# Two stacked LSTM and feed-forward pairs on one core: set-up and end laid out anew, and VectorE's network operations placed anew

### What does this kernel compute?

```python
x = x + L0_ffn(lstm(x, cond, Wx0, Wh0, b0))   # routed spline network
x = x + L1_ffn(lstm(x, cond, Wx1, Wh1, b1))   # 64 small relu sums

def lstm_step(h, c, xw):                       # 128 times, one after the other
    i, f, o, g = split(xw + h @ Wh, 4)
    c = sigmoid(f) * c + sigmoid(i) * tanh(g)
    h = sigmoid(o) * tanh(c)

def L0_ffn(x):      # two scores by signatures, first cluster, then tile in it
    tile = route(x @ cluster_signs.T, x @ signatures.T)
    comp = tanh(gelu(x @ Wc1 + bc1) @ Wc2 + bc2)
    hh = relu(comp @ w1[tile] + b1[tile])
    y = x + (hh @ w2[tile] + b2[tile]) * directions[tile] * scale
    return layer_norm(y) * gamma + beta

def L1_ffn(x):
    s = x @ Win + bin
    g = sum_j relu(s * W1[:, j] + b1[:, j]) * W2[:, j] + b2
    return g @ Wout + bout
```

### What does the change do?

Six things at once. The places of VectorE's routing, spline and inner-sum operations move, and none is left at `(odd, 2)`; two of ScalarE's, the tanh of the scores and one relu, move with them. The output product of layer 1's network moves from half step 6 to 10, to columns of its own, and one input product of layer 0 from 10 to 6. In the set-up the signatures go first, the second layer's weights are split in two pieces and placed on, the tables are done two steps earlier, GpSimd adds beta to one chunk per step where it was two, and its sums over the signatures come earlier. Loads of x behind the first chunks are issued after the tables. At the end the last chunk's output is made in two parts, bias first, and the last step's rows are stored alone. The last step but one has a buffer of its own, filled before GpSimd's low part.

```diff
-ROUTE_AT = [(1, 1), (1, 2), (2, 0), (2, 1), (2, 2), (3, 0), (3, 1), (3, 2), (4, 0), (4, 1), (4, 2), (5, 0), (5, 1), (5, 2),
-            (6, 0), (6, 1), (7, 1)]
-SPLINE_AT = [(8, 1), (8, 2), (9, 0), (9, 1), (10, 1), (11, 1), (12, 1)]
+ROUTE_AT = [(0, 1), (0, 2), (1, 0), (1, 1), (2, 0), (2, 1), (2, 2), (3, 0), (3, 1), (4, 0), (4, 1), (4, 2), (5, 0), (6, 0),
+            (6, 1), (7, 0), (7, 0)]
+SPLINE_AT = [(8, 1), (8, 2), (9, 0), (9, 1), (10, 0), (11, 1), (12, 1)]
-INNER_AT = [(12, 2), (13, 1), (14, 1), (14, 2), (15, 1), (16, 1), (18, 1), (20, 1)]
-OUT_AT = (6, 2)
-FIRST_X_AT, L0_X_AT = [9, 10, 11, 12], [10, 12]
+INNER_AT = [(10, 1), (12, 2), (13, 1), (14, 2), (15, 1), (21, 1), (22, 2), (23, 1)]
+INNER_END_AT = [(10, 1), (12, 2), (13, 1), (14, 2), (15, 1), (18, 1), (20, 1), (21, 1)]
+OUT_AT, OUT_END_AT = (11, 0), (6, 2)
+FIRST_X_AT, L0_X_AT = [8, 9, 10, 11], [6, 12]
-FFN1_END_AT, FFN1_IN_AT = 6, [8, 9]
+FFN1_END_AT, FFN1_LAST_END_AT, FFN1_IN_AT = 10, 6, [8, 9]
-TANHS_AT, GELU_AT, S1_AT = (1, 0), (2, 1), (9, 0)
+TANHS_AT, GELU_AT, S1_AT = (0, 0), (2, 1), (9, 0)
-RELU_AT = [(10, 0), (11, 0), (12, 0), (14, 0), (15, 0), (16, 0), (18, 0), (19, 0)]
-BIAS0_AT, BIAS1_AT = [(6, 0), (8, 1)], [(4, 0), (5, 0)]
+RELU_AT = [(10, 0), (11, 0), (12, 0), (14, 0), (15, 0), (17, 0), (18, 0), (19, 0)]
+BIAS0_AT, BIAS1_AT = [(4, 0), (5, 0)], [(6, 0), (8, 1)]
-X_BETA_FROM = 4
+X_BETA_FROM = 5
+CSUM_AT = [3, 5]
...
 # GpSimd: beta onto x
-                if half % 2 == 1 and after == 1 and 0 <= step - X_BETA_FROM < CHUNKS // 2:
+                if half % 2 == 1 and after == 1 and X_BETA_FROM <= step < X_BETA_FROM + CHUNKS - 1:
-                    for n in range(2 * (step - X_BETA_FROM), 2 * (step - X_BETA_FROM) + 2):
+                    n0 = step - X_BETA_FROM
+                    for n in range(n0, n0 + 1 if n0 < CHUNKS - 2 else CHUNKS):
...
+                    if on_pool and t == STEPS - 2:
+                        last_bent(t)
                     if c.real:
                         low_part(l, c, step_)
-                    if on_pool:
+                    if on_pool and t < STEPS - 2:
                         last_bent(t)
...
 # TensorE: output product of layer 1's network
-                    pe.matmul(ps_d[:, 0:D], inner[:, :], wout2[:, :], start=True, stop=False, skip_group_check=True)
-                    pe.matmul(ps_d[:, 0:D], ones3[:, :], biasb[:, CH:], start=False, stop=True,
+                    pe.matmul(out_ps, ones3[:, :], biasb[:, CH:], start=True, stop=False, skip_group_check=True)
+                    pe.matmul(out_ps, inner[:, :], wout2[:, :], start=False, stop=True,
                               skip_group_check=True).then_inc(ffn1_ps_ready, 1)
...
+                        last_bias(outs_last[0])
+                        last_bias(outs_last[1])
+                        last_out(outs_last[0], STEPS - 1)
+                        last_out(outs_last[1], STEPS)
...
 # ScalarE: second layer's weights
-                if half == 13:
-                    act.wait_ge(l1_rest, 1)
-                    nc.scalar.activation(whb[1][:, 1], wh[1][:, :], ACT.Identity).then_inc(l1_scaled, 1)
+                if half in (14, 16):
+                    act.wait_ge(l1_rest, 2)
+                    at = slice(0, 2 * D) if half == 14 else slice(2 * D, 4 * D)
+                    nc.scalar.activation(whb[1][:, 1, at], wh[1][:, at], ACT.Identity).then_inc(l1_scaled, 1)
...
 # VectorE: second layer's weights, now behind lstm_cell
+            def second_weights(half):
+                at = slice(0, 2 * D) if half in (10, 30) else slice(2 * D, 4 * D)
+                if half in (10, 12):
+                    dve.wait_ge(l1_scaled, 4)
+                    nc.vector.tensor_tensor(wh[1][:, at], wh[1][:, at], whb[1][:, 0, at], ALU.subtract).then_inc(l1_rest, 1)
+                if half in (30, 32):
+                    dve.wait_ge(l1_scaled, 6)
+                    nc.vector.tensor_tensor(whb[1][:, 2, at], wh[1][:, at], whb[1][:, 1, at], ALU.subtract).then_inc(l1_w_ready, 1)
...
 # set_up(n): table work
-                if n == 8:
+                if n == 6:
                     dve.wait_ge(w_table, 160)
...
+            sp.wait_ge(o_ready, CHUNKS + 1)
+            sp.dma_start(out_dram[LAST][STEPS - 1:], o_last[TOK - B:, :]).then_inc(last_stored, 16)
```

More of the change, by code:

```diff
@@ L76 @@
 CLUSTER_AT, RSTD_AT = (4, 0), (10, 1)
-X_BETA_FROM = 4
+X_BETA_FROM = 5
+CSUM_AT = [3, 5]
+FIRST_BIAS_AT = [(3, 0), (6, 0)]
 def steps_at(places, half, which):
@@ L252, in build @@
         knots_last = sb("knots_last", [2 * M, HALF, B])
+        bent_six = sb("bent_six", [2 * M, HALF, B])
         bent_last = sb("bent_last", [2 * M, HALF, B])
@@ L255, in build @@
         inner_last = sb("inner_last", [2 * M, TOK])
+        o_last = sb("o_last", [TOK, D])
         o_tok = [sb(f"o_tok{p}", [TOK, D]) for p in range(2)]
@@ L263, in build @@
         ps_d = ps("ps_d", [128, 512])
-        turn_ps, h_tok_ps = ps_b[:, 0:128], ps_c[:, 256:256 + D]
+        turn_ps, h_tok_ps, out_ps = ps_b[:, 0:128], ps_c[:, 256:256 + D], ps_d[:, TOK:TOK + D]
+        outs_last = [ps_b[0:TOK - B, 0:D], ps_c[:, 0:D]]
         w_lstm0_x = sem("w_lstm0_x")
@@ L269, in build @@
         table_loaded = sem("table_loaded")
+        w_sig, w_norm = sem("w_sig"), sem("w_norm")
         w_bias0, w_bias, w_cond, w_table = sem("w_bias0"), sem("w_bias"), sem("w_cond"), sem("w_table")
         x_loaded = [sem(f"x_loaded{n}") for n in range(4)]
+        last_stored = sem("last_stored")
         out_stored = [sem(f"out_stored{p}") for p in range(2)]
@@ L345, in _ @@
             sp.dma_start(bias3[:, CH:], row("L1_ffn_bout").to_broadcast([3, D])).then_inc(w_bias, 16)
-            sp.dma_start(sig_raw[:, :], io["signatures_turned"]).then_inc(w_ffn0, 16)
+            sp.dma_start(sig_raw[:, :], io["signatures_turned"]).then_inc(w_sig, 16)
             sp.dma_start(score_w[:, SCORES:], io["L0_ffn_compress_w1"]).then_inc(w_ffn0, 16)
@@ L360, in _ @@
             sp.dma_start(x_t[:, 7:10], io["x_turned"][:, 7:10]).then_inc(x_t_loaded[3], 16)
-            for n in range(4):
-                sp.dma_start(x_beta[:, 4 * n:4 * n + 4], io["x_tokens"][:, 4 * n:4 * n + 4]).then_inc(x_loaded[n], 16)
+            sp.dma_start(beta[:, :], row("L0_ffn_norm_beta").to_broadcast([128, D])).then_inc(w_norm, 16)
+            sp.dma_start(gamma[:, :], row("L0_ffn_norm_gamma").to_broadcast([128, D])).then_inc(w_norm, 16)
+            sp.dma_start(x_beta[:, 0:4], io["x_tokens"][:, 0:4]).then_inc(x_loaded[0], 16)
             for half in range(2):
@@ L369, in _ @@
                 sp.dma_start(table[at, C_DIR:C_ALL], io["L0_ffn_directions"]).then_inc(w_table, 16)
+            for n in range(1, 4):
+                sp.dma_start(x_beta[:, 4 * n:4 * n + 4], io["x_tokens"][:, 4 * n:4 * n + 4]).then_inc(x_loaded[n], 16)
             sp.dma_start(x_t[:, 10:13], io["x_turned"][:, 10:13]).then_inc(x_t_loaded[4], 16)
@@ L388, in body @@
                 if c.real:
+                    rows = (STEPS - 1) * B if c.n == LAST else TOK
                     sp.wait_ge(o_ready, c.count(1, 1))
-                    sp.dma_start(out_dram[c.index()], o_tok[p][:, :]).then_inc(out_stored[p], 16)
+                    sp.dma_start(out_dram[c.index()][0:rows // B], o_tok[p][0:rows, :]).then_inc(out_stored[p], 16)
             run_rounds(sp, body)
+            sp.wait_ge(o_ready, CHUNKS + 1)
+            sp.dma_start(out_dram[LAST][STEPS - 1:], o_last[TOK - B:, :]).then_inc(last_stored, 16)
             for p in range(2):
                 sp.wait_ge(out_stored[p], 16 * CHUNKS // 2)
+            sp.wait_ge(last_stored, 16)
         @block.gpsimd
@@ L423, in fill @@
                 c = r - 1
-                if r.first and (half, after) in ((9, 1), (11, 1)):
+                if r.first and after == 1 and half in CSUM_AT:
                     tiles = sig_t[:, :].rearrange("d (c j) -> d c j", c=NC)
-                    if half == 9:
+                    if half == CSUM_AT[0]:
                         pool.wait_ge(sig_ready, 1)
-                    for j in range(1, 4) if half == 9 else range(4, TPC):
+                    for j in range(1, 4) if half == CSUM_AT[0] else range(4, TPC):
                         if j > 1:
@@ L466, in last_bent @@
                 pool.wait_ge(last_knots_ready, t + 1)
-                if t:
+                if 0 < t < STEPS - 2:
                     pool.wait_ge(last_sums_ready, t)
-                nc.gpsimd.tensor_tensor(bent_last[:, :, :], knots_last[:, :, :],
+                nc.gpsimd.tensor_tensor((bent_six if t == STEPS - 2 else bent_last)[:, :, :], knots_last[:, :, :],
                                         kb1[:, :].unsqueeze(2).to_broadcast([2 * M, HALF, B]), ALU.add).then_inc(last_bent_ready, 1)
@@ L517, in h_part @@
                 if l == 1 and c.first and s == 0:
-                    pe.wait_ge(l1_w_ready, 2)
+                    pe.wait_ge(l1_w_ready, 3)
                 if c.first and s == 0:
@@ L627, in fill @@
```

(89 more changed lines are left out.)

7 lines of the change are left out of this document (1 added, 6 removed).

### What did one profiled run look like?

The page is one execution under the profiler, slowest core; times in us unless marked ns, Lnnn a source line. Parts: engine busy times, 40 slices in busy tenths (PEclk is TensorE's granted clock), DMA queues, the critical chain, the costliest instruction groups (busy, mean ns, idle before and its releaser), DMA issues.

```text
span 324.5 us, 14743 instructions
## 1 busy us (share of the span) xinstructions
PE 284.4 (88%) x5727; PEld 252.4 (78%) x5727; DVE 263.5 (81%) x1681; ACT 206.6 (64%) x855; POOL 93.9 (29%) x371
## 2 busy tenths in 40 slices
PE   5876888999999999999999999999999998867542
PEld 5454677989898989898989898889899897745431
DVE  3658668788898889898989888888989898876484
ACT  3543545477777777776767676777777776654441
POOL 2164422223232323232323232323232323121341
PEclk9999996555555555555555555555555555555555
DMA  4720000000000000000000000000000000000000
GB/s 134 244 68 8 3 0 5 2 4 3 11 3 12 3 10 5 12 2 6 10 2 13 2 11 4 12 2 12 3 11 6 10 3 12 3 9 2 10 2 17
DMA packets 7826, 5.62 MB, mean 17 GB/s; under 512 B 3401, under 2 KB 6732, under 8 KB 7756
## 3 DMA queue, kind: packets, MB, share of 16 engines
q1 hardware_dynamic: 7468, 4.41, 4.8%
q10 hardware_dynamic: 288, 0.27, 0.2%
HBM read 3.62 MB, written 1.05 MB: 14 GB/s over the span
## 4 chain that ended last, share of the span: by engine, by line
PE 53%; DVE 29%; ACT 11%; issue 5%; DMA 1%; POOL 1%; POOLq 0%; DVEq 0%
PE pre L534 32%; PE pre L508 10%; DVE mixed L1014 6%; DVE h_high L1027 5%; DVE gates L1021 5%; ACT gates L776 4%; ACT cell_tanh L780 4%; DVE inner L1118 3%; PE ps_d L631 2%; PE ps_d L561 2%; PE ps_a L549 2%; DVE h_now L1032 2%; PE ps_c L567 2%; PE pre L592 1%; ACT relus L788 1%
## 5 line engine op out<-in xcount | busy, mean ns | idle before, releaser
L534 PEld LDWEIGHTS pre<-h_high,whb 128*128 128x128 bf16 x3048 | 113.7, 107 | 54.7 <-DVE h_high L1027 45.7
L534 PE MATMUL pre<-h_high,whb 128*128 128x16 f16 x3048 | 127.0, 177 | 27.1 <-DVE h_high L1027 24.2
L418 POOL TENSOR_TENSOR h_low<-h_now,h_high 128x16 f16<-128x16 f32 x256 | 58.4, 228 | 216.6 <-DVE h_now L1032 216.6
L534 PE MATMUL pre<-h_low,whb 128*128 128x16 f16 x2032 | 95.9, 176 | 0.6 <-POOL h_low L418 0.6
L780 ACT ACTIVATE cell_tanh<-gates 128x16 f32<-128x16 f32 x256 | 55.2, 216 | 58.0 <-DVE gates L1021 43.0
L776 ACT ACTIVATE gates<-pre 128x64 f32<-128x64 f32 x256 | 56.6, 221 | 44.7 <-PE pre L534 39.7
L508 PE MATMUL pre<-x_t,wx 128*128 128x128 f32 x200 | 74.5, 482 | 3.0 <-ACT pre L756 1.3
L534 PEld LDWEIGHTS pre<-h_low,whb 128*128 128x128 bf16 x2032 | 75.5, 105 | 1.3 <-POOL h_low L418 0.8
L1014 DVE SCALAR_TENSOR_TENSOR mixed<-gates 128x48 f32<-128x48 f32 x256 | 53.0, 207 | 24.5 <-ACT gates L776 19.5
L1027 DVE TENSOR_TENSOR h_high<-mixed,cell_tanh 128x16 f16<-128x16 f32 x256 | 44.7, 174 | 20.6 <-ACT cell_tanh L780 13.2
L788 ACT ACTIVATE relus<-s,kb,kw 128x128 f32<-128x128 f32 x120 | 57.8, 482 | 0.0
(11 more groups left out here) (165 smaller groups left out, 304.0 us busy)
## 6 DMA issues: line engine op xcount, KB each, us to landing
x_beta<-in_x_tokens SPq DMA_DIRECT2D x4, 256.0 KB, 5.1
out_x<-o_tok SPq DMA_DIRECT2D x16, 64.0 KB
x_t<-in_x_turned SPq DMA_DIRECT2D x5, 192.0 KB, 2.9
wh<-in_L_cond_Wh SPq DMA_DIRECT2D x2, 256.0 KB, 3.3
wx<-in_L_cond_Wx ACTq DMA_DIRECT2D x1, 256.0 KB, 3.3
wx<-in_L_cond_Wx SPq DMA_DIRECT2D x1, 256.0 KB, 4.5
x_t<-in_x_turned SPq DMA_DIRECT2D x1, 64.0 KB, 2.9
beta<-in_L_ffn_norm_beta SPq DMA_DIRECT2D x1, 64.0 KB, 3.0
```

The source lines that it names most:

```text
L418: nc.gpsimd.tensor_tensor(h_low[l][p][:, now], h_now[l][:, :], h_high[l][p][:, now], ALU.subtract).then_inc(part_ready[l][1], 1)
L534: mm = pe.matmul(pre[l][p][:, q, s], whb[l][:, wp, g * D:(g + 1) * D], h_part_of(l, was, part, before), start=False, stop=True, skip_group ...
```

### How long did it take before?

| what | value |
|---|---|
| median of 3 runs | 326.23 us (326.19 to 326.31) |
| profiled execution, its own time | 326.31 us |
| its span in the trace | 324.5 us |
| busy over the span | PE 284.4, DVE 263.5, ACT 206.6, POOL 93.9 us |
| chain that ended last | PE 53%, DVE 29%, ACT 11%, issue 5% |
| 15 to 35 us (layer 0 and set-up) | PE 14.81, DVE 14.37, ACT 9.69, POOL 10.33 of 20 us, granted clock 1.00 |
| 35 to 55 us | PE 17.22, DVE 14.32, ACT 10.38, POOL 5.13 of 20 us, granted clock 0.89 |
| 155 to 215 us (both layers) | PE 58.38, DVE 53.58, ACT 43.81, POOL 17.16 of 60 us, granted clock 0.50 |
| 300 to 324.5 us (end) | PE 10.53, DVE 14.72, ACT 8.41, POOL 8.12 of 24.5 us |

### What was expected?

With both layers running, TensorE was taken as the limit; rounds 0 and 1 as a chain of latencies. From 326.2 us, 2.8 (rounds), 2.0 (set-up) and 0.8 (end) were taken off, giving 320.6 us, range 316.5 to 325.0.

### Did it help?

Run time went down by 0.72%.

| what | before | after |
|---|---|---|
| median | 326.27 us (326.19 to 326.48, 4 runs) | 323.72 us (323.65 to 324.17, 4 runs) |
| ratio, 95% interval | | 0.9928 (0.9916 to 0.9940) |
| span of the profiled execution | 324.5 us | 321.9 us |
| DVE busy / POOL busy | 263.5 / 93.9 us | 259.3 / 91.4 us |
| 155 to 215 us: PE, DVE busy of 60 us | 58.38, 53.58 us | 58.77, 52.32 us |

The account below looks back on a forecast made before the run.

Parts of the forecast that it names:

- The set-up: Rounds 0 and 1, a chain of latencies: spreading and halving operations should save about 2 us of 3.2 us too much.
- GpSimd's pairs of beta sums: Set-up, rounds 0 and 1: said to hold back the low part of h; no size of its own.
- The second reason: Set-up: large operations of VectorE and ScalarE stand in the way of the steps; no size of its own.
- The full rounds: Fourteen rounds: moving VectorE operations should give back about 0.2 us a round, 2.8 us in all.
- the reduction behind its state: Half step 3 of a round: holds VectorE for 0.13 us before the mix of half step 4 can start.
- The way to a slower kernel: Operations ahead of the cell or its tanh: 0.4 us longer a round, 5.6 us over 14 rounds, time 329.0 us.
- TensorE is the limit: Rounds with both layers: TensorE busy 58.38 of 60 us, the wait chain elsewhere only in short stretches.
- TensorE's idle share: Within a round of 16.83 us: worth about 0.45 us, part of it coming from VectorE.
- The end: Kernel's end: bias product off the path, VectorE no longer held by GpSimd, smaller last store; about 0.8 us together.
- The bias product: At the end: 0.31 us of bias product leaves the path, part of the 0.8 us.
- the new buffer: Last step but one: GpSimd's operation no longer holds VectorE, part of the end's 0.8 us.
- the small last store: At the end: the last store is an eighth of the size, part of the 0.8 us.

### Why the prediction came out wrong

**The set-up was forecast at 2 us and brought 2.8 us.** The forecast read the slow steps rightly: between steps 4 and 10 of layer 0 a step took 2.57 us in place of 2.03, and now it takes 2.04. Of its two reasons the first was wrong. It named GpSimd's pairs of beta sums, which were said to hold back the low part of h; with the pairs put back the kernel took 324.13 us, with 326.58 for the kernel before on that chip, so they are worth 0.1 us. In the kernel before, a pair ended at 19.50 us, and the next low part started at 20.16 us, when h was ready. Taking the pairs out of rounds 0 and 1 puts beta sums into round 2, which got 0.43 us longer for it. The second reason, large operations in the queues, is the one that held.

**The main cause of the measured gain is the new order of the set-up on VectorE, and with it of GpSimd's signature sums.** With only the table work two steps later the kernel took 325.21 beside 326.58 us, where the change as a whole brought 2.55 us: this part costs 1.2 us by the differences and 0.8 us by the start of round 2 in the traces. With the scores' weights, the subtraction for the second layer's weights and the signature sums late as well it took 326.50 us, beside 326.47 for the kernel before, and round 2 started another 1.51 us later. Not all of that was lost in the kernel before. 0.72 us arose in steps 5 and 6 of layer 0, in which the subtraction and the signature sums stand. The other 0.77 us arose where the routing, at its new place ahead of the state, waited 0.82 us for scores that came late, which the kernel before does not do. So the order carries about 0.8 + 0.7 = 1.5 us of the 2.9 us by which round 2 starts earlier. VectorE runs its queue in order: before, the table and routing operations kept a mix waiting for 0.96 us after its gates were ready. By the Trainium skill (PSUM — Partial Sum Buffer, section Engine vs sequencer instructions) the queues of ScalarE, VectorE and GpSimd are strict FIFO; the trace agrees with that 0.96 us. A second part is the bias of the first input products, which ScalarE now sets some steps earlier; set late again, it cost 0.8 us (324.81 beside 326.58 us; 0.7 us by the start of round 2), as an input product waited 1.29 us at the head of TensorE's queue. Against these, the new places of the network operations lose 0.45 us before round 2. That leaves about 1.0 us of the 2.9 us that no run separated.

**The full rounds were forecast to give 2.8 us and gave 0.4 us; this is the step that failed.** It said that moving VectorE's operations from behind the state saves 0.2 us a round. The saving was there: half steps 3, 5 and 8 of a round got 0.30 us shorter, 0.13 us of it in half step 3, as forecast for the reduction behind its state. It counted only what was taken away. The operations must stand somewhere, and half steps 4, 7 and 11 got 0.25 us longer. In half step 11 the output sum now stands between mix and cell:

```profile
170.25 0.21 DVE L1044 SCALAR_TENSOR_TENSOR mixed<-gates 128x48 f32<-128x48 f32 x1
170.38 0.28 DVE L1193 TENSOR_TENSOR o_tok<-ps_d,x_tok 128x128 f32<-128x128 f32 x1
170.58 0.17 DVE L1051 SCALAR_TENSOR_TENSOR gates<-mixed 128x16 f32<-128x16 f32 x1
```

From mix to cell it is 0.33 us here, where it is 0.24 in a half step with nothing between, and the half step is 0.07 us longer. The move of the output product is an exchange: half step 6 got 0.12 us shorter and half step 10 0.12 us longer. In the chain of waits, before, the product and its bias stand in half step 6 and an input product in half step 10:

```profile
168.06 0.63 PE ps_d L631 x2
168.69 0.11 PE ps_d L632
...
172.17 0.63 PE pre L508 x2
```

After it is the other way round:

```profile
164.62 0.63 PE pre L525 x2
...
168.72 0.17 PE ps_d L652
168.90 0.54 PE ps_d L653 x2
```

The way to a slower kernel that the forecast named, operations ahead of the cell, did occur. In half step 10 the batch-norm statistics also push the cell back, by 0.08 us, but the chain there is on TensorE:

```profile
169.03 0.20 DVE L1044 SCALAR_TENSOR_TENSOR mixed<-gates 128x48 f32<-128x48 f32 x1
169.15 0.29 DVE L1173 BATCH_NORM_STATS2 stats<-y 128x6 f32<-128x128 f32 x1
169.35 0.16 DVE L1051 SCALAR_TENSOR_TENSOR gates<-mixed 128x16 f32<-128x16 f32 x1
```

In sum most rounds are 0.07 us shorter, not 0.2, and VectorE stood idle in two of them where before it did in one, for a reason that stays open. With the old places of the full rounds back the kernel took 323.71 us beside 326.58, no slower than with the new ones, since what the new places win in full rounds they lose in rounds 1, 16 and 17 (0.45 us before round 2 and about 0.5 us at the end).

**"TensorE is the limit" was wrong as a statement on the whole round.** The busy share of 58.38 in 60 us suggested it. With one fp32 product of 0.57 to 0.63 us left out of half step 4, a round took 16.79 us, where a kernel with the product took 16.79 us on the same chip. The kernel as a whole took 323.91 us beside 326.47 for the kernel before, no less than with the product (323.72 beside 326.27). The chain of waits of the kernel after, around that half step, shows why:

```profile
161.77 0.23 ACT gates L806
...
162.02 0.21 DVE mixed L1044
162.23 0.13 DVE picked L1122
162.36 0.09 DVE gates L1051
...
162.48 0.23 ACT cell_tanh L810
...
162.72 0.17 DVE h_high L1057
```

From 161.75 to 163.80 us the chain is on ScalarE and VectorE, through two half steps, and what TensorE does then is free. So TensorE's idle share was no measure of what a better order of VectorE could give. In other half steps the chain does run through TensorE, for 10.5 of the 16.8 us of a round, so the forecast was right for the larger part of a round as far as the chain tells; no run tested it.

**The end was forecast to give 0.8 us and lost 0.6 us; this step failed too.** The forecast saw only the last chunk. About 0.5 us were lost in rounds 16 and 17, which it did not count, and behind the last mix 0.2 us. Three things are read in the trace; a run bears on the first alone. First, the output product now stands in half step 10. In rounds with both layers this is harmless, but in round 17 TensorE waits there for `s`, and the product then stands ahead of the state's (timeline of PE, after):

```profile
302.94 0.27 PE L652 MATMUL ps_d<-biasb,ones 128*128 128x128 bf16 x1 [0.71 <-ACT s L861]
...
303.00 0.74 PE L653 MATMUL ps_d<-wout,inner 128*128 128x128 f32 x2
303.54 0.51 PE L551 MATMUL pre<-h_high,whb 128*128 128x16 f16 x12
```

h was ready at 303.17 us. With the places of the full rounds as in the kernel before, the same product started 0.06 us after its h, and from round 16 to 18 the lead over the kernel before went from 3.12 to 3.08 us, where the change's went from 3.29 to 2.78 us. Second, the last inner sum of the last but one chunk moved by a half step, and two of them now stand ahead of the last steps' relu (DVE, after):

```profile
315.12 0.80 DVE L1148 SCALAR_TENSOR_TENSOR inner<-relus,kw,inner 128x128 f32<-128x128 f32 x2
316.04 0.29 DVE L1224 SCALAR_TENSOR_TENSOR sums_last<-bent_six,kw 128x128 f32<-128x128 f32 x1
```

From the last mix to this relu it is 2.38 us, and before it was 2.06 (316.44 to 318.50 us), so the new buffer, which ended a wait of 0.29 us for GpSimd, won nothing. The bias product did leave the path, but for less than its 0.31 us: from the last output product's start to the end of the sum it is 1.12 us, and was 1.23. Third, the small last store waits behind a large one (SyncE):

```profile
318.26 1.48 SPq L401 DMA_DIRECT2D out_x<-o_tok  x2
319.79 0.44 SPq L405 DMA_DIRECT2D out_x<-o_last  x1
```

Its rows were ready at 319.21 us, and it is issued at 319.79. From the end of the last sum to the end of the span it is 2.69 us, and was 2.61.

### What carries over to other kernels?

Where in-order engines serve a recurrence, find for each late step which operation of the same queue stands in front of it; a large operation belongs where its engine would wait for another anyway, and moving it pays only if its new place is free too. A busy share near one names no bound for each place of a loop: leave one product out and see whether the next starts earlier, and say the answer for that place alone. Putting one old part back into a new kernel can make a wait that the old kernel never had, so look in the trace where the loss arises. A placement that is right for the full rounds should be looked at again in the rounds in which one layer is missing.

### What did the runs show of the hardware?

VectorE and GpSimd slow each other in both directions: GpSimd's 128x16 difference took 0.60 us beside a 128x512 subtraction of VectorE and 0.21 us otherwise, and VectorE's 128x16 cell took 0.47 us beside GpSimd's sums and 0.17 otherwise. By the Trainium skill (SBUF — State Buffer, section SBUF: two separate sides) the two share a port pair that one of them locks for a whole instruction, VectorE also where it has two SBUF inputs and the GpSimd operation reads SBUF; these rows agree with that.

TensorE's granted clock made no difference in the steps with layer 0 alone. In the kernel with the first bias set late, as in the kernel before, the granted clock was 0.50 (1.2 GHz) from 16 to 42 us, where the kernel after had 1.00 (2.4 GHz). One window of each, the kernel with the late bias first: the window and its length, the busy time of PE, PEld, DVE, ACT and POOL, then the granted clock, and what the DMA moved:

```profile
26.00:34.00 8.00, 7.13 (x93) 4.89 (x93) 5.23 (x34) 4.45 (x20) 2.86 (x9) 0.50 0.04 8
```

```profile
26.00:34.00 8.00, 6.75 (x84) 4.51 (x83) 5.24 (x37) 4.80 (x20) 2.39 (x9) 1.00 0.03 5
```

The five steps from 9 to 14 took 10.40 us at 0.50 and 10.39 us at 1.00.
